# Routing place read complete from PSUM: region base folded into the running token count

## The diff under test

`seen` starts at `expert * 33` in each of the 128 partitions in place of zero, so that the ones matmul sums it to `expert * 4224`, and PSUM holds the complete row number. For that, `seen`, `onehot`, `before` and the ones matrix go from bf16 to f16. Of the four VectorE operations that follow (add the base, times one-hot, reduce by sum, cast to int32) two are left: times one-hot straight from PSUM, and a reduce by maximum that writes int32. The counts after the pipeline then hold the bases too, which the plan subtracts and the filler DMAs use. The setup has one more memset on GpSimd, and on VectorE one more column and one memset fewer.

```diff
-        before = sb("before", [P, P], BF16)
+        before = sb("before", [P, P], F16)
+        ones_p = sb("ones_p", [P, P], F16)
-        base_e = sb("base_e", [P, NE])
+        seats_col = sb("seats_col", [P, 1])
-        onehot = sb("onehot", [P, 2, NE], BF16)
-        seen = sb("seen", [P, 2, NE], BF16)
-        place = sb("place", [P, 2, NE])
+        onehot = sb("onehot", [P, 2, NE], F16)
+        seen = sb("seen", [P, 2, NE], F16)
-        placef = sb("placef", [P, 2, 1])
...
-                n = sp.value_load(counti[0:1, e:e + 1], min_val=0, max_val=B * T)
-                sp.dma_start(rows_dram[bass.ds(n + e * REGION, P), :], filler[:, :]).then_inc(s("fill"), 16)
+                n = sp.value_load(counti[0:1, e:e + 1], min_val=0, max_val=e * REGION + B * T)
+                sp.dma_start(rows_dram[bass.ds(n, P), :], filler[:, :]).then_inc(s("fill"), 16)
...
+            nc.gpsimd.memset(ones_p[:], 1.0).then_inc(s("consts"), 1)
...
-            v.memset(seen[:, 0, :], 0.0).then_inc(s("zeros"), 1)
...
-                v.tensor_scalar(base_e[:], iota_e[:], float(REGION), None, ALU.mult).then_inc(s("iota_set"), 1)
+                v.tensor_scalar(seen[:, 0, :], iota_e[:], float(REGION // P), None, ALU.mult).then_inc(s("iota_set"), 1)
+                v.tensor_scalar(seats_col[:], k_i[:], float(REGION), None, ALU.mult).then_inc(s("iota_set"), 1)
...
-                    v.tensor_tensor(place[:, b], rank_ps, base_e[:], ALU.add).then_inc(s("rank_read"), 1)
+                    v.tensor_tensor(place2[:, b], rank_ps, onehot[:, b], ALU.mult).then_inc(s("rank_read"), 1)
...
-                if live(p9):
-                    wait(dve, "rank_read", p9 + 1)
-                    v.tensor_tensor(place2[:, b9], place[:, b9], onehot[:, b9], ALU.mult).then_inc(s("place_set"), 1)
...
                 if live(p9):
-                    wait(dve, "place_set", p9 + 1)
-                    v.tensor_reduce(placef[:, b9], place2[:, b9], AX.X, ALU.add).then_inc(s("placef_set"), 1)
+                    wait(dve, "rank_read", p9 + 1)
+                    slot = (phase - 9) % VB
+                    wait(dve, f"scat{slot}", 16 // VB * (p9 - slot))
+                    v.tensor_reduce(dest[:, slot], place2[:, b9], AX.X, ALU.max).then_inc(s("dest_set"), 1)
...
-                if live(p9):
-                    wait(dve, "placef_set", p9 + 1)
-                    slot = (phase - 9) % VB
-                    wait(dve, f"scat{slot}", 16 // VB * (p9 - slot))
-                    v.tensor_copy(dest[:, slot], placef[:, b9]).then_inc(s("dest_set"), 1)
...
-                v.tensor_scalar(tiles_i[:], b6[0:NE, 16:17], float(P - 1), None, ALU.add).then_inc(s("plan"), 1)
+                v.tensor_scalar(tiles_i[:], b6[0:NE, 16:17], seats_col[0:NE, 0:1], float(P - 1), ALU.subtract, ALU.add
+                                ).then_inc(s("plan"), 1)
...
-                    mm(rank_ps, onesb[:], seen[:, b], start=False, stop=True).then_inc(s("rank_done"), 1)
+                    mm(rank_ps, ones_p[:], seen[:, b], start=False, stop=True).then_inc(s("rank_done"), 1)
...
```

More of the change, by code:

```diff
@@ L270, in gated_block @@
             s(name)
-        N_CONSTS = 10
+        N_CONSTS = 11
         N_SMALL = 11
@@ L383, in _ @@
             pool.wait_ge(s("adds0"), 1)
-            pool.wait_ge(s("consts"), 5)
+            pool.wait_ge(s("consts"), 6)
             for part in range(3):
                 nc.gpsimd.memset(add_pick[32 * part:32 * part + 1, :], 1.0).then_inc(s("consts"), 1)
-                pool.wait_ge(s("consts"), 6 + part)
-            nc.gpsimd.affine_select(out=before[:], in_=onesb[:], compare_op=ALU.is_gt, fill=0.0, base=0,
+                pool.wait_ge(s("consts"), 7 + part)
+            nc.gpsimd.affine_select(out=before[:], in_=ones_p[:], compare_op=ALU.is_gt, fill=0.0, base=0,
                                     pattern=[[1, P]], channel_multiplier=-1).then_inc(s("consts"), 1)
@@ L628, in _ @@
             for e in range(1, NE, 2):
-                n = act.value_load(counti[0:1, e:e + 1], min_val=0, max_val=B * T)
-                act.dma_start(rows_dram[bass.ds(n + e * REGION, P), :], filler[:, :]).then_inc(s("fill"), 16)
+                n = act.value_load(counti[0:1, e:e + 1], min_val=0, max_val=e * REGION + B * T)
+                act.dma_start(rows_dram[bass.ds(n, P), :], filler[:, :]).then_inc(s("fill"), 16)
             act.wait_ge(s("table_set"), 2)
@@ L663, in _ @@
             v.memset(bv_wide[:], 0.0).then_inc(s("zeros"), 1)
-            dve.wait_ge(s("zeros"), 10)
+            dve.wait_ge(s("zeros"), 9)
             v.memset(vblk[0:T, :, :, :, 8:9], 1.0).then_inc(s("zeros"), 1)
@@ L730, in setup_late @@
                 v.tensor_scalar(step_e[:], iota_e[:], 0.5 / NE, None, ALU.mult).then_inc(s("iota_set"), 1)
-                v.tensor_scalar(base_e[:], iota_e[:], float(REGION), None, ALU.mult).then_inc(s("iota_set"), 1)
+                v.tensor_scalar(seen[:, 0, :], iota_e[:], float(REGION // P), None, ALU.mult).then_inc(s("iota_set"), 1)
+                v.tensor_scalar(seats_col[:], k_i[:], float(REGION), None, ALU.mult).then_inc(s("iota_set"), 1)
                 v.tensor_copy(k_col[:], k_i[:]).then_inc(s("const_set"), 1)
-                dve.wait_ge(s("iota_set"), 3)
+                dve.wait_ge(s("iota_set"), 4)
                 dve.wait_ge(s("gate_tok_set"), 2)
@@ L1148, in count_tokens @@
                 pe.wait_ge(s("maxT_set"), NP)
-                mm(b6[:, 0:NE], onesb[:], seen[:, NP % 2], start=True, stop=True)
-                mm(b6[0:NE, 16:17], seen[:, NP % 2], onesb[:, 0:1], start=True, stop=True).then_inc(s("count_done"), 1)
+                mm(b6[:, 0:NE], ones_p[:], seen[:, NP % 2], start=True, stop=True)
+                mm(b6[0:NE, 16:17], seen[:, NP % 2], ones_p[:, 0:1], start=True, stop=True).then_inc(s("count_done"), 1)
             def add_tiles():
```

## The computation

```python
x = x + tanh(g_xattn) * attention(layernorm(x), ctx, ctx, bias, bias, mask, attn_mask)   # 16 heads of 8
xf = layernorm(x).reshape(-1, 128)
expert_idx = argmax(xf @ Wr.T + br, axis=-1)                     # 8 experts
h = relu(einsum('td,efd->etf', xf, W1) + b1[:, None, :])         # 128 -> 512
y = einsum('etf,edf->etd', h, W2) + b2[:, None, :]               # 512 -> 128
x = x + tanh(g_ffn) * y[expert_idx, arange(4096)]
```

## The kernel as it stood

| what | value |
|---|---|
| time, median of 3 runs (lowest to highest) | 417.99 us (409.01 to 422.4) |
| profiled execution, its own time | 406.59 us |
| its span | 404.8 us |
| PE busy | 324.5 us (80%) |
| DVE busy | 247.8 us (61%) |
| ACT busy | 229.7 us (57%) |
| POOL busy | 235.6 us (58%) |
| granted TensorE clock, mean | 0.949 |

### One profiled run, no edit

The page is one execution under the profiler, slowest core; times in us unless marked ns, Lnnn a source line. Parts: engine busy times, 40 slices in busy tenths (PEclk is TensorE's granted clock), DMA queues, the critical chain, the costliest instruction groups (busy, mean ns, idle before and its releaser), DMA issues.

```text
span 404.8 us, 14400 instructions
## 1 busy us (share of the span) xinstructions
PE 324.5 (80%) x4552; PEld 263.2 (65%) x4553; DVE 247.8 (61%) x865; ACT 229.7 (57%) x676; POOL 235.6 (58%) x462
## 2 busy tenths in 40 slices
PE   1168798897898888898989876584499998989991
PEld 0056676786777777777777766473277676767771
DVE  5427347896988888888989897982123232333320
ACT  1045577887888888888888875363123333323330
POOL 7053837858888888888888875541013333433342
PEclk9999989999999999999999999758579999999998
DMA  2751994353352525252525220001211111111100
GB/s 72 179 187 34 285 274 111 82 120 74 72 129 70 131 65 130 65 130 65 130 66 130 63 74 17 7 31 56 55 35 50 49 46 48 53 54 50 53 14 0
DMA packets 85968, 34.00 MB, mean 84 GB/s; under 512 B 70125, under 2 KB 81943, under 8 KB 85926
## 3 DMA queue, kind: packets, MB, share of 16 engines
q1 hardware_dynamic: 83046, 28.84, 28.8%
q0 software_dynamic: 2304, 4.33, 3.2%
q10 hardware_dynamic: 576, 0.28, 0.2%
HBM read 28.48 MB, written 5.48 MB: 84 GB/s over the span
## 4 chain that ended last, share of the span: by engine, by line
PE 34%; issue 20%; POOL 19%; DVE 10%; SPq 5%; DMA 5%; ACT 3%; POOLq 1%; ACTq 1%; DVEq 0%
PE bank L1225 11%; POOL routed_rows L440 4%; PE score_ps L1212 3%; PE score_ps L1207 3%; POOL bias_m L462 3%; POOL row L411 3%; POOL rstd L411 3%; PE score_ps L1173 2%; PE score_ps L1213 2%; PE score_ps L1214 2%; DMA bias_in<-in_fside_Bx16xSxS_dram 2%; POOL shift L414 2%; PE bank L1223 2%; PE bank L1199 1%; POOL shift L409 1%
## 5 line engine op out<-in xcount | busy, mean ns | idle before, releaser
L492 POOL DMA_INDIRECT out_dram<-ffn_tiles,tile_in x40 | 38.8, 970 | 84.0 <-DVE ffn_tiles L952 83.7
L462 POOL TENSOR_TENSOR bias_m<-bias_in,halfmask 128x1024 f32<-128x1024 f32 x32 | 75.4, 2356 | 3.0 <-DMA bias_in<-in_fside_Bx16xSxS_dram 3.0
L944 DVE TENSOR_TENSOR ffn_tiles<-bank,ffn_tiles 128x128 f16<-128x128 f32 x40 | 11.7, 292 | 72.0 <-ACT ffn_tiles L638 72.0
L1059 PE MATMUL scoreT_ps<-ident,score 128*128 128x128 f32 x256 | 49.8, 288 | 0.5 <-issue 0.4
L1061 PE MATMUL scoreT_ps<-maxT,pick 128*128 128x128 bf16 x256 | 47.5, 224 | 0.0
L440 POOL DMA_INDIRECT routed_rows<-row_out,dest x32 | 34.0, 1062 | 23.0 <-issue 17.7
L1225 PE MATMUL bank<-w2T,ffn_tiles 128*128 x320 | 47.2, 292 | 0.0
L645 ACT ACTIVATE ffn_tiles<-score_ps 128x512 f32<-128x512 f32 x40 | 23.9, 597 | 38.0 <-PE score_ps L1214 38.0
L758 DVE SCALAR_TENSOR_TENSOR score<-bias_m,score_ps 128x1024 f32<-128x1024 f32 x32 | 39.1, 1220 | 9.1 <-POOL bias_m L462 7.2
L1225 PEld LDWEIGHTS bank<-w2T,ffn_tiles 128*128 128x128 f32 x320 | 39.5, 194 | 2.7
L1059 PEld LDWEIGHTS scoreT_ps<-ident,score 128*128 128x128 f32 x256 | 37.5, 146 | 4.8 <-issue 1.0
(11 more groups left out here) (205 smaller groups left out, 931.9 us busy)
## 6 DMA issues: line engine op xcount, KB each, us to landing
bias_in<-in_fside_Bx16xSxS_dram SPq DMA_DIRECT2D x64, 256.0 KB
tile_in<-routed_rows SPq DMA_DIRECT2D x40, 68.0 KB, 1.8
ctx_in<-in_ctx_dram SPq DMA_DIRECT2D x32, 64.0 KB, 3.1
w2raw<-in_L_ffn_W_dram SPq DMA_DIRECT2D x1, 2048.0 KB, 15.7
out_dram<-ffn_tiles,tile_in POOLq DMA_INDIRECT x40, 2.2
routed_rows<-row_out,dest POOLq DMA_INDIRECT x32, 2.4
routed_rows<-filler SPq DMA_DIRECT2D x5, 68.0 KB, 1.6
routed_rows<-filler ACTq DMA_DIRECT2D x4, 68.0 KB, 1.6
```

Source lines behind the costliest of these rows:

```text
L462: nc.gpsimd.tensor_tensor(bias_m[:, b], bias_in[:, b], halfmask[:, :].rearrange("p (a s) -> p a s", a=1).to_broadcast([P, H, T]), ALU.add) ...
L492: nc.gpsimd.indirect_dma_start(out=out_rows, out_offset=bass.IndirectOffsetOnAxis(ap=tile_in[:, buf, W_ID:W_ID + 1].bitcast(U32), axis=0), ...
L1059: mm(o, score[:, b, 2 * r:2 * r + 2, :].rearrange("p h s -> p (h s)"), ident[:], is_transpose=True, start=True, stop=False, skip_group_che ...
```

## Expected

The prediction took GpSimd to bound the steady attention steps, so the removed VectorE operations gain only about 1 us at fill and drain, against some 0.2 us of setup: a gain of about 1 us, 416.0 us forecast, range 408 to 422 us.

## Timing with the edit

Run time went up by 3.1%.

The changed kernel takes 418.75 us in the median of 10 runs (417.1 to 423.89), the kernel before 408.75 us in its 10 (404.54 to 422.4). The ratio is 1.031, with a 95% interval of 1.025 to 1.037: slower by 3.1%. Every ratio here leaves out the runs that lie over 1.5% above the fastest of their kernel, of before those from 411.79 us up; the medians over all runs have a ratio of 1.024.

What follows compares the result with a forecast made beforehand.

Steps and rivals of the forecast that it cites:

- GpSimd bounds the steady steps: Steady attention steps: two successive indirect DMAs of GpSimd start 6.75 us apart, with no wait for VectorE.
- the 0.31 us of the two operations taken out only makes VectorE's idle 0.64 us and its held add longer: Steady steps: removing VectorE operations of 0.16 and 0.15 us only lengthens its waits, so it is worth nothing.
- half of the 0.31 us as a gain at fill and drain: Some six to eight steps at the pipeline's ends: half the removed time gained, the rest hid latency; about 1 us.
- The f16 add to seen, the running token count, is held like the bf16 one: VectorE's add to seen in steady steps: f16 is as narrow as bf16, so held back alike behind GpSimd; 1.04 us.
- the sum is a gain of about 1 us: Whole kernel: nothing in steady steps, about 1 us at fill and drain, some 0.2 us setup cost; about 1 us gained.
- the 0.2 us for the setup: Setup before the attention loop: the extra memset and column cost some 0.2 us.
- the strongest way to slower is ranked under the bias addition, 427 us: Attention steps: shifted order puts a VectorE operation under GpSimd's bias addition, half a microsecond in 20 steps; slower, chance 0.09.

## Review

### Why the prediction was wrong

**The main cause.** The attention loop has two rhythms, and every profiled execution that got into the slow one, in the twelfth step or later, stayed there until the loop's last steps. In the fast one VectorE's small operations run ahead of GpSimd's 2.35 us bias addition and a step takes 6.75 us. In the slow one a step takes 7.5 to 7.7 us: a small operation of VectorE (in the changed kernel ranked, which compares the router's logits with their maximum) starts a moment behind the bias addition and is held for 1.4 to 2.3 us, or, in every fifth step of the changed kernel's profile, TensorE is about 2 us late under a fallen clock. Either makes GpSimd late, then TensorE and VectorE. The change leaves the fast step as it is and makes the slow one 0.14 us shorter (7.52 against 7.66 us), but it makes it nearly certain that the kernel gets into the slow rhythm: 12 of 12 executions took 417.1 to 424.9 us. The kernel before had 30 of 45 at or below 412 us. The changed kernel with VectorE's operations in another order had 8 of 13 from 403.8 to 408.6 us; with one or two operations put back into the freed slots, and f16, folding and setup kept, 8 of 16 were at or below 408.7 us.

**Step: GpSimd bounds the steady steps.** Right for the fast rhythm: 6.75 us a step, in the kernel before and in the first fast steps of the changed one. The reordered kernel, which keeps the change, takes 1.0005 (0.996 to 1.005) of the time of before over the runs in the fast rhythm, so the change, with that order, brings nothing there.

**Step: the 0.31 us of the two operations taken out only makes VectorE's idle 0.64 us and its held add longer.** The result, worth nothing, was right for the fast rhythm, the way to it was not. Nothing was freed. In one fast step of each kernel it takes 0.64 us from the start of the reduce to top to that of onehot, the last operation of that chain: 153.86 to 154.50 us with four operations, 102.02 to 102.66 us with two. Each operation in that chain waits for the one before, and the removed ones had run in the gaps. I had named the hidden latency, but counted half of the 0.31 us as a gain at fill and drain. In the slow rhythm, where VectorE does end the wait, 0.14 us of it was a gain.

**Step: the f16 add to seen, the running token count, is held like the bf16 one.** Right: 1.13 us in a fast step of the changed kernel and in the same step of the kernel before. With bf16 again for these operands of the changed kernel, three of four runs were still at 417.3 to 422.5 us.

**Step: the sum is a gain of about 1 us.** This is the step that failed. It took the rhythm of the one profile of before, at 406.59 us, as the only one and summed durations within it. The times of before already spoke against that: 409.01, 417.99 and 422.4 us. I read their spread as noise that widens the range, and took their median of 417.99 us, a time of the slow rhythm, as the base. It was the second rhythm: delaying TensorE once, by some 2 us in one step, put the kernel before at 420.6 to 424.3 us in all four runs, with steps of 7.66 us until the loop's last ones. The terms themselves were small beside it, and not all were sound. No run shows the 0.2 us for the setup: the first bias addition started at 24.1 to 24.7 us in the profiles with the new setup, and at 24.2 and 24.3 us in the two with the old one. The forecast of 416.0 us also lies 1 us lower than 417.99 us less the gain of about 1 us, and nothing accounts for that.

**Step: the strongest way to slower is ranked under the bias addition, 427 us.** This is what happened, by the row that I had quoted for it (ranked at 2.25 us in the kernel before, which its trace shows twice and not once), and I gave slower 9 chances in 100. I took it for a loss of half a microsecond in 20 steps that happen to collide; it is 0.77 us in a steady step (7.52 - 6.75) and 14.9 us over 20 steps of the profile, because a late step makes the next one late. The measured 418.75 us fell inside the range of 408 to 422 us and near 416.0 us by luck, as the base of 417.99 us was a time of the slow rhythm: the interval of the ratio (1.025 to 1.037) excludes the gain that was forecast.

**What stays open.** Two ways into the slow rhythm are seen. One is a fall of TensorE's clock to half (0.50 from 106 to 108 us in the changed kernel), for which VectorE then waited 1.13 us. What sets such a fall off is not shown: in the same step the kernel before had the same idle pieces of TensorE (1.26 and 0.45 us), and its clock stayed full from 60 to 240 us. So it isn't shown whether the change makes the falls likelier. The other is a lost race: in two profiles of kernels with the two operations gone, onehot, the one-hot row of the expert, started 0.01 us behind the bias addition in step 15 and was held 2.4 us. In the profile with an extra two-input operation this happened too, in step 17, so why an empty slot ahead of ranked makes the fall so much likelier, though it moves no start in the fast steps by more than some hundredths of a microsecond, is not shown; that putting an operation of either kind into it brings the fast rhythm back in part is (6 of 12). Nor is it shown that the hold alone keeps the rhythm up. Letting GpSimd wait for ranked took 434.3 us: it put in a wait of up to 2.5 us and moved the hold to onehot, which then took about 2.3 us in each slow step. No run took the hold away, and the recurring fall of the clock may have its part. A way out is seen in all ten profiles, the changed kernel's too: an operation of VectorE was held under the eighth bias addition, then GpSimd idled 2.5 to 3.1 us ahead of its first indirect DMA, and the step after that was fast. I read this as a late GpSimd that lets VectorE get ahead again, as a late TensorE lets it fall behind; no run tests it. The changed kernel itself was not run again beside the experiments; 12 of 12 in the slow rhythm, and 3 of 4 for its bf16 twin, tell the odds only roughly.

### What to carry to other kernels

If the times of a tuned kernel lie in two groups, find the second rhythm before costing a change: a profile shows mostly one, and a small change can do more by deciding which of them runs than by what it saves. Where a short VectorE operation with two SBUF inputs starts within some tenths of a microsecond of a long GpSimd operation that reads SBUF, look at that distance before the operation's own time. Ordering the operations to widen it, from 0.1 to 0.3 us for onehot, brought 8 of 13 runs back here; but an operation in the empty slot brought back 6 of 12 with the distance left at 0.1 us, so that the distance is what counts is not shown. Operations between dependent ones of the same engine may be free, so taking them out may save nothing: it saved nothing in the fast step here and 0.14 us in the slow one.

### What the runs showed of the hardware

- An operation with one tensor input can be held as well: onehot, a tensor_scalar of 128x8 from f32 to 16 bits in SBUF, with one scalar per partition, took 2.36 us when it started 0.01 us behind GpSimd's bias addition, and 0.23 us otherwise. The Trainium skill, "SBUF — State Buffer", section "Who interferes with whom", lists tensor_scalar among the operations that can enter a mode with two ports; by that, the trace agrees.
- Starts in a profile that lie within some hundredths of a microsecond do not tell which engine comes second: in the kernel before, place2, with two inputs in SBUF, started 0.03 us behind the bias addition (234.83 against 234.80 us) and still took 0.16 us; ranked, 0.15 us behind it, took 2.28 us.
- The granted clock of TensorE fell to half with no long pause before it: in the changed kernel it was busy 1.40 and 1.62 us in the two stretches of 2 us around the fall, and its idle pieces in the 6 us before were 1.13 us once and at most 0.45 us after that. In the slow rhythm, with idle pieces of 1.56 us, this came back (0.50 from 130 to 132, from 168 to 170 and from 242 to 244 us), while the profiled execution of before had no fall from 60 to 240 us. The mean clock over the execution was 0.914 to 0.931 in the 12 executions of the changed kernel, and 0.949 in the profiled one of before.
